# Laying a unit's two experts on alternate channels, with one transfer of 64 outer entries for their routing rows

## The diff under test

Only layer 0 is changed. The host lays the channels of a unit's two experts alternately (channel 0 of the first, channel 0 of the second, channel 1 of the first, and so on) in all three weight matrices, so the two routing rows must alternate over the partitions as well. The transfer's access pattern turns from 2 rows, each repeated 64 times, into 64 repeats of 2 rows. Bytes, tile and number of transfers stay the same. The two rows of the shared expert are both ones, and its weights keep their order.

```diff
@@ -1768,8 +1768,8 @@
                     base, to = v * ROUTE_ROWS[l], wb[n % WB_RING]
                     if l == 0:
-                        sp.dma_start(to[:], scratch[0][base + 2 * u:base + 2 * u + 2, :].unsqueeze(1)
-                                     .broadcast_to([2, 64, HALF])).then_inc(m["wb_in"][n % WB_RING], 16)
+                        sp.dma_start(to[:], scratch[0][base + 2 * u:base + 2 * u + 2, :].unsqueeze(0)
+                                     .broadcast_to([64, 2, HALF])).then_inc(m["wb_in"][n % WB_RING], 16)
                     else:
                         for lo, hi, e in experts_of(u):
                             sp.dma_start(to[lo:hi, :], scratch[1][base + e:base + e + 1, :].broadcast_to([hi - lo, HALF]))\
@@ -1884,9 +1884,10 @@
     ex = np.zeros((UNITS0, 128, 3, 128), f)
-    ex[:-1, :, 0] = i["L0_ffn_w1"].reshape(-1, 128, D).transpose(0, 2, 1)
-    ex[:-1, :, 1] = i["L0_ffn_w3"].reshape(-1, 128, D).transpose(0, 2, 1)
-    ex[:-1, :, 2] = i["L0_ffn_w2"].transpose(0, 2, 1).reshape(-1, 128, D)
+    woven = lambda w: w.reshape(-1, 2, F0, D).transpose(0, 2, 1, 3).reshape(-1, 128, D)
+    ex[:-1, :, 0] = woven(i["L0_ffn_w1"]).transpose(0, 2, 1)
+    ex[:-1, :, 1] = woven(i["L0_ffn_w3"]).transpose(0, 2, 1)
+    ex[:-1, :, 2] = woven(i["L0_ffn_w2"].transpose(0, 2, 1))
```

## The program it belongs to

```python
x = x + tanh(g_xattn[0]) * L0_xattn(layernorm(x), ctx_1024, ...)
x = x + tanh(g_ffn[0])   * L0_ffn(layernorm(x), ...)
x = x + tanh(g_xattn[1]) * L1_xattn(layernorm(x), ctx_1024, ctxb_2048x8, ...)
x = x + tanh(g_ffn[1])   * L1_ffn(layernorm(x), ...)

# L0_ffn: E = 64 experts, F = 64 channels, 128 model dims
topk_idx, topk_w = _route(x, gate_weight, e_bias)      # 8 of 64
h = silu(einsum('ech,efh->ecf', xe, w1)) * einsum('ech,efh->ecf', xe, w3)
ye = einsum('ecf,ehf->ech', h, w2)
out = segment_sum(ye[...] * flat_w[:, None], flat_t, num_segments=T)
shared = silu(x @ shared_gate.T) * (x @ shared_up.T) @ shared_down.T
return out + shared
```

## The kernel as it stood

| | us |
|---|---|
| median of 3 runs (1174.97 to 1178.06) | 1177.86 |
| the profiled execution | 1178.84 |
| its span | 1177.0 |
| TensorE matmul busy | 980.1 |
| VectorE busy | 685.9 |
| ScalarE busy | 529.9 |
| GpSimd busy | 270.8 |
| share of "DMA wb<-routing" in the chain that ended last | 6% |

### One profiled run, no edit

The page is one execution under the profiler, slowest core; times in us unless marked ns, Lnnn a source line. Parts: engine busy times, 40 slices in busy tenths (PEclk is TensorE's granted clock), DMA queues, the critical chain, the costliest instruction groups (busy, mean ns, idle before and its releaser), DMA issues.

```text
span 1177.0 us, 24416 instructions
## 1 busy us (share of the span) xinstructions
PE 980.1 (83%) x9702; PEld 637.3 (54%) x9702; DVE 685.9 (58%) x1428; ACT 529.9 (45%) x1152; POOL 270.8 (23%) x272
## 2 busy tenths in 40 slices
PE   5798999999999856764856766698999999998898
PEld 2255666666666544542543433255666665565686
DVE  7868676776775434421342332767577878762744
ACT  4045556656656512111312111045577777676443
POOL 3402012112111022221232322101023321321454
PEclk9588999999999987666897765557699999999999
DMA  7803142243031022223243343102144133311676
GB/s 194 194 2 82 22 103 59 52 97 86 18 77 49 19 78 91 83 81 117 89 119 102 101 117 112 31 2 61 39 102 96 47 76 92 78 49 46 170 201 155
DMA packets 47709, 99.73 MB, mean 85 GB/s; under 512 B 7494, under 2 KB 38419, under 8 KB 47596
## 3 DMA queue, kind: packets, MB, share of 16 engines
q1 hardware_dynamic: 47596, 98.18, 32.1%
HBM read 58.17 MB, written 0.65 MB: 50 GB/s over the span
## 4 chain that ended last, share of the span: by engine, by line
PE 30%; DMA 7%; issue 4%; DVE 3%; ACT 3%; SPq 2%; POOL 2%; POOLq 0%; DVEq 0%; ACTq 0%
PE ps L1405 10%; PE po L1426 7%; DMA wb<-routing 6%; PE pm L1371 3%; ACT probs L1049 2%; DVE mx_part L498 2%; PE ps L1611 2%; DMA wts<-in_experts 2%; PE po L1640 1%; PE pm L1611 1%; PE pc L1331 1%; PE pc L1344 1%; SPq L1760 1%; PE pm L1640 1%; POOL oraw L961 1%
## 5 line engine op out<-in xcount | busy, mean ns | idle before, releaser
L1049 ACT ACTIVATE probs<-ps 121x400 f32<-121x400 f32 (+1 forms) x768 | 356.7, 503 | 218.3 <-PE ps L1409 124.8
L1405 PE MATMUL ps<-qst,kst 128*121 128x400 f32 (+3 forms) x768 | 322.7, 466 | 26.9 <-ACT probs L1049 26.1
L498 DVE TENSOR_REDUCE mx_part<-pm 100x2 f32<-100x964 f32 x184 | 204.6, 1158 | 79.0 <-PE pm L1371 78.9
L1405 PEld LDWEIGHTS ps<-qst,kst 128*121 128x121 f32 (+3 forms) x768 | 143.4, 191 | 146.2 <-ACT probs L1049 90.3
L1426 PE MATMUL po<-probs,vaug 121*32 121x100 f32 x6144 | 180.7, 261 | 1.5 <-ACT probs L1049 1.5
L501 DVE CUSTOM_DVE_ANT_0 junk<-pm,negq 100x964 bf16<-100x964 f32 x128 | 143.6, 1158 | 52.0 <-PE pm L1371 51.6
L1426 PEld LDWEIGHTS po<-probs,vaug 121*32 121x32 f32 x6144 | 136.3, 114 | 55.2 <-ACT probs L1049 32.4
L648 DVE TENSOR_TENSOR w_lo<-wts,w_hi 128x256 fp32r<-128x256 f32 x110 | 52.9, 481 | 193.8 <-ACT w_hi L1128 193.5
L1128 ACT CAST w_hi<-wts 128x256 fp32r<-128x256 f32 x110 | 44.2, 402 | 232.8 <-DMA wts<-in_experts 232.7
L1371 PE MATMUL pm<-khi,qbd 32*100 32x482 f32 x752 | 128.6, 494 | 18.8 <-DVE mx_part L501 9.2
L1611 PE MATMUL ps<-qsel,w_hi 128*128 128x400 f32 x220 | 120.2, 546 | 11.3 <-DVE w_lo L648 11.3
(11 more groups left out here) (241 smaller groups left out, 1104.4 us busy)
## 6 DMA issues: line engine op xcount, KB each, us to landing
kst<-khi SPq DMA_DIRECT2D x128, 180.5 KB, 4.0
wts<-in_experts SPq DMA_DIRECT2D x110, 192.0 KB, 8.7
wb<-routing SPq DMA_DIRECT2D x98, 200.0 KB, 4.1
ctxT<-in_ctxT SPq DMA_DIRECT2D x16, 722.0 KB, 4.6
kst<-klo SPq DMA_DIRECT2D x64, 180.5 KB, 3.9
kst<-kst SPq DMA_DIRECT2D x7, 180.5 KB, 3.8
wb<-routing SPq DMA_DIRECT2D x8, 150.0 KB, 3.6
qsel<-qhi SPq DMA_DIRECT2D x8, 100.0 KB, 2.3
```

Of the source, the lines that this page charges most:

```text
L498: ins = nc.vector.tensor_reduce(parts[:, 2 * i:2 * i + 2, j, x], bank, AX, ALU.max)
L1049: nc.scalar.activation(probs[t % 2][0:r, g * GQ:(g + 1) * GQ], ps[0:r, n % 2, 0:GQ], ACT.Exp, scale=SCALE).then_inc(s["probs_ready"], 1)
L1405: mm = nc.tensor.matmul(ps[0:r, n % 2, 0:GQ], kst[b % 2][0:rows, g, t * KEY_TILE:t * KEY_TILE + r], qst[b % 2][0:rows, g * GQ:(g + 1) * GQ ...
```

## Measured

Change in run time: -14.1%.

The changed kernel takes 1007.5 us (median of 4 runs, 1002.8 to 1017.7), beside 1176.4 us of the kernel before: a ratio of 0.859 with a 95% interval of 0.851 to 0.866. The forecast was 1011 us (975 to 1062).

A forecast was written before the change was run, and what follows sets the result against it. The prediction took layer 0's steps to be bound by the spreading of the routing rows. From 1178 us it took 152 for the steps and 15 for the clock: 1011 us, range 975 to 1062 us.

The forecast's parts named there:

- What bounds the kernel there: Layer 0's steps: GpSimd idles about 3.6 us before each product until spread rows land; two engines carry each transfer.
- How far the steps fall: Layer 0's 66 steps: they fall from 332 us to 180 us, which takes 152 us off the path.
- two bounds: Layer 0's steps: TensorE's work at full clock, 154 us, and 32.5 MB at layer 1's 184 GB/s, 177 us.
- The clock: The 110 us after layer 0's steps, at clock 0.62: 15 us more gain if denser steps leave the clock high.
- The other side: Layer 0's transfers: re-reading two DRAM rows sets their time; period grows 0.3 us, whole 1198 us; slower chance 0.02.

## Review

### Why the prediction was right, and the step of it that failed

The main cause: a step's transfer of routing rows, which spreads two rows over the 128 channels, had 2 outer entries; with these it took 4.6 to 4.7 us and set the pace of all 66 steps of layer 0. Laying the experts alternately lets it have 64 outer entries, and 331.0 us of steps became 171.4 us; the whole kernel gained 168.9 us by medians (1176.4 to 1007.5). That the outer count is the cause, and not the layout, shows in a kernel with the old layout and two transfers of 64 entries: 1019.6 us. It shows as well in the dose: 1176 us with 2 outer entries, 1053 with 4, 1026 with 8 (these two in the old layout, with each row stored two and four times), 1007.5 with 64. And it shows in layer 1, when that was given transfers of 2 entries: its steps went from 1.77 to 4.7 us (medians) and the kernel from 1007.5 to 1128.0 us.

The Trainium skill has the mechanism on its page "DMA: Bandwidth & Descriptors", section "Why a DMA increments its semaphore by 16 and not by 1": a transfer issued from SyncE is split over the largest number of engines, 16 at most, that divides the outermost sizes (other than 1) of both its source and its destination. The runs agree: a step takes 4.7 us at 2 entries and 2.71 us at 4, and at 8 the transfer is no longer the bound of dense steps (1.76 us). The trace doesn't name the engines of a transfer, so their number is inferred from these times.

Point by point:

- What bounds the kernel there. The prediction said that layer 0's steps wait for the spread rows, since GpSimd idled 3.6 us before each 1.03 us product while no engine was full, and that 2 outer entries mean 2 DMA engines. Right in the wait: with 64 entries the same products come every 1.76 us in dense stretches, and TensorE's down product ends the wait. The number of engines fits the times, as said above, but is inferred.
- How far the steps fall. The prediction took 180 us for the 66 steps, from two bounds: TensorE's work at full clock (154 us) and the stretch's 32.5 MB at the rate that layer 1 reached, 184 GB/s (177 us). The steps took 171.4 us, at 187 GB/s and a clock of 0.95. So the term was 8 us too small: 160 us came, 152 were forecast. Neither bound held as one. The kernel whose layer 1 was given transfers of 2 entries has the same layer 0 and moved 192 GB/s there, in 167.4 us, so 184 GB/s was not a limit; and TensorE was busy 146.7 us at 0.95, which is 139 us at full clock by the working that gave 154. Another 4 us came from the start, where the first rows land earlier, which was not in the sum.
- Where the rest is. It isn't 66 times 1.77 us (117 us), since the second half's routing and the next attention's keys and values lie between the steps on the in-order queues. In the trace after, ScalarE waits 4.9 us for weights until 471.9 us, after SyncE had stored the second half's rows (from 461.3 us) and issued two context loads of 722 KB; from 483 us on, pieces for the next attention's keys stretch a step to 3.9 us, with TensorE released by VectorE's low parts of the keys. These are two examples; how the 54 us above the 117 divide was not measured.
- The clock. This is the step that failed. The prediction gave 15 us more for a clock that would come out of denser steps high, as the 110 us after them had run at 0.62. The attention behind layer 0's steps became 9 us shorter in the profiled run (343.9 to 334.8 us), but the runs don't tie that to the denser steps. The kernel with the cost put into layer 1 (transfers of 2 entries there, all else as changed) has the same layer 0 (66 steps in 167.4 us) and spent 342.2 us there, 2 us less than before, at a clock of 0.69. The kernel with 4 outer entries, with slower steps (211.2 us), spent the least, 332.4 us, at 0.77.

  What comes around the opening of this attention is much the same in all six traces: VectorE is busy 17 to 18 of the first 20 us and TensorE only 11 to 13, and in the first or second 20 us the clock is at its lower level (0.50 or 0.51, 1.2 GHz). What differs is the fifth 20 us. There the clock is 0.92 in the changed kernel and 0.94 with 4 entries, which spent 334.8 and 332.4 us; it is 0.50 before, 0.51 with 8 entries and with two transfers of 64, and 0.65 in the kernel with the cost in layer 1, and these four, whose clock dips a second time there, spent 341.0 to 343.9 us. That last kernel is the changed one up to this point. So this second dip can come or stay away without any edit, and most of the 9 us can't be put down to the denser steps. Why it comes is open. A smaller part of the term may be real: in the first 20 us the clock was 0.60 to 0.63 behind dense steps, and 0.50 or 0.51 before and with 4 entries, and the three kernels with dense steps and the second dip took 1.7 to 2.9 us less than the kernel before. With one trace of each, that is an estimate.
- The other side. The prediction's way to a slower kernel was that re-reading two rows of DRAM sets the transfer's time. The kernel with two transfers of 64 entries, which re-reads each row just as often, excludes it.

The windows of 20 us in the trace after that show the opening and the dip (in each row TensorE's busy time comes first; the last three numbers are the granted clock, the DMA share and GB/s):

```profile
core 0: us, PE busy (x) PEld busy (x) DVE busy (x) ACT busy (x) POOL busy (x), PEclk, DMA share, GB/s
577.00:597.00 20.00, 11.06 (x39) 3.70 (x37) 18.02 (x18) 1.82 (x3) 3.22 (x4) 0.61 0.00 0
597.00:617.00 20.00, 18.27 (x137) 10.17 (x137) 12.75 (x16) 7.48 (x17) 0.00 (x0) 0.50 0.12 39
617.00:637.00 20.00, 18.84 (x211) 11.03 (x210) 16.15 (x34) 11.18 (x24) 0.00 (x0) 0.78 0.00 1
637.00:657.00 20.00, 17.51 (x205) 9.89 (x202) 13.81 (x16) 10.43 (x23) 4.11 (x5) 0.73 0.28 65
657.00:677.00 20.00, 19.50 (x259) 12.29 (x256) 16.34 (x20) 13.11 (x27) 0.00 (x0) 0.92 0.37 81
```

And the same stretch of the kernel before, counted from the end of its steps. The second to fourth rows are alike; the first began at 0.50 there in place of 0.61, and the fifth fell back to 0.50:

```profile
741.00:761.00 20.00, 12.51 (x39) 4.03 (x37) 17.40 (x17) 1.16 (x3) 2.69 (x4) 0.50 0.00 0
761.00:781.00 20.00, 17.61 (x136) 9.92 (x137) 12.70 (x16) 7.98 (x16) 0.00 (x0) 0.50 0.14 39
781.00:801.00 20.00, 18.85 (x207) 10.82 (x208) 16.33 (x34) 11.10 (x23) 0.00 (x0) 0.77 0.00 1
801.00:821.00 20.00, 17.52 (x203) 10.27 (x203) 14.30 (x16) 10.13 (x23) 4.11 (x5) 0.74 0.26 60
821.00:841.00 20.00, 19.94 (x170) 12.16 (x169) 10.47 (x13) 8.39 (x17) 0.00 (x0) 0.50 0.39 85
```

The fifth 20 us of the kernel with the cost in layer 1, whose work is that of the changed kernel up to here:

```profile
651.00:671.00 20.00, 19.94 (x199) 12.32 (x199) 12.12 (x15) 9.99 (x21) 0.00 (x0) 0.65 0.41 89
```

So the total came out close partly by luck, because two errors offset: in the profiled runs the steps and the start gave 163.5 us where 152 were forecast, and the attention gave 9.1 where 15 were.

### What to carry to other kernels

Look at the outermost count of a transfer's two access patterns, above all of a broadcast: with a pattern of 2 rows times 64 repeats dense steps took 2.7 times as long as with 64 repeats of 2 rows and the same bytes (4.7 us against 1.76, where the next bound took over), and 8 outer entries were enough to take it off the pace of dense steps, though the whole kernel stayed 18 us above the one with 64. A cheap way without touching the data is to cut such a transfer into one per row (1019.6 us against 1007.5 here). In a profile the sign is a regular wait for one transfer while the DMA engines' mean share is low, and the harm isn't confined to that transfer: the full-width transfers behind it on the same queue look slow too, so the row with the longest landing or the longest issue (here the weights) need not be the culprit.

### What the runs showed of the hardware

- An estimate from the steps' periods: if a transfer of 2 or 4 outer entries is carried by as many engines, and the weights by all 16, an engine moved 114.7 kB in 4.7 us (24.4 GB/s) with 2 entries and 63.5 kB in 2.71 us (23.4 GB/s) with 4, for rows of 1,600 bytes. The Trainium skill's page "DMA: Bandwidth & Descriptors", section "Specifications", gives about 27 GiB/s (29 GB/s) for one engine, which is somewhat more than these.
- A transfer with few outer entries holds up the issuing engine: issues of the weights behind it took 4 us each on SyncE with 2 outer entries (3.9 us in layer 1, when that was given 2), 0.85 us with 4, and 0.33 us with 64.
- The mean DMA share hides it: 0.32 in the stretch of layer 0's steps before, and 0.25 in layer 1's steps when they were given 2 outer entries, with the spread rows' transfer as the bound both times.
- The attention behind the steps varied between 332.4 and 343.9 us in six profiled executions with the same work in it. The two short ones had a clock of 0.92 and 0.94 in the fifth 20 us, the four long ones 0.50 to 0.65; that is a spread of about 1% of the whole, of which no experiment here ties more than 3 us to an edit.
